# Moving the transposes of the next slot's gathered rows to the head of the step

## The chip, the cores and the metric

The kernel runs on one core of one Trainium2 chip. The time is device microseconds of one execution; of the kernel before there are three runs, with a median of 1021.27 us (1020.13 to 1027.28). One more execution was taken with the profiler, and all views of the profile are of that one.

## The reference

The input is 32 batches of 256 nodes with 256 features. A graph layer comes first: `rel = adj.T * (q k^T)`, each row divided by its norm, times `v`, added to `x`. Then a mixture of experts works on all 8192 tokens (each normalised row is a token):

```python
logits = xt @ Wg + bg
top_vals, top_idx = jax.lax.top_k(logits, 2)
top_probs = jax.nn.softmax(top_vals, axis=-1)
gate_w = zeros((T, 8)).at[arange(T)[:, None], top_idx].add(top_probs)
for each expert:
    h = jax.nn.silu(xt @ w1) * (xt @ w3)      # 256 -> 512
    y = y + g[:, None] * (h @ w2)             # 512 -> 256
```

The result is `x + y`, all in float32. The kernel computes each float32 product as three products of rounded halves ("hi" and "lo").

## The kernel before, in words

The first part (the graph layer, and the choice of experts) fills about a third of the span and is not changed. The second part does the experts. Tokens are sorted into **slots** of 128 rows that all go to one expert; there are 135 slots. Every slot passes these stations, and each name is a tile or a semaphore of the code:

- POOL **gathers** the slot's 128 rows from HBM: it copies the row numbers to `gather_id` (L627) and issues an indirect DMA into `xg` (L630), which has two buffers.
- PE **transposes** the rows, two 128x128 blocks (L1184, `transpose_x`), into one PSUM bank; ACT rounds that to `xgt_hi` (L753), DVE makes the rest `xgt_lo` (L1011). These two tiles have one buffer each.
- PE does twelve **up products** (512 columns each, L1037): six with w1, six with w3. ACT takes silu of the first sum into `h` (L767), DVE multiplies with the second (L1023).
- PE transposes `h`, four blocks (L1199); ACT makes `ht_hi` (L762), DVE `ht_lo` (L1019).
- PE does twelve **down products** (256 columns each); ACT scales them by the gate into `y` (L774, two buffers).
- POOL **adds** `y` to the output rows in HBM: it copies the row numbers to `scatter_id` (L639) and issues an indirect DMA that accumulates (L644).

The order of the work is the order in which each engine's program is written; no scheduler moves anything. Step s of the loop on PE does: the transposes of h of slot s-1, the up products of slot s, the transposes of the gathered rows of slot s+1, a load of a register with the place of that slot's weights (L1178), and the down products of slot s-1. ACT does in step s: `ht_hi` of s-1, silu of s, `xgt_hi` of s+1, `y` of s-1. DVE: `ht_lo` of s-1, the product `h` of s, `xgt_lo` of s+1. POOL: the gather of slot s+2, then the add of slot s-1. So on POOL the gather of slot k stands behind the add of slot k-4, and the add waits for `y` of that slot:

```python
if (s + 2).within(SLOTS):
    gather(s + 2)
if (s - 1).within(SLOTS):
    add(s - 1)
```

The first three steps and the last ones are written out; the rest run in loops of four steps (two on POOL).

Of the kernel before, what the change touches and what calls it, by code (L numbers as in the profile page):

```python
# [78 lines left out]
def wait(eng, sem, count):  # L79

    if isinstance(count, int):
        if count <= 0:
            return
    else:

        assert count.min_val > 0
    eng.wait_ge(sem, count)
# [8 lines left out]
def graph_and_experts(nc, x, adj, w_q, w_k, w_v, w_gate, b_gate, w_1, w_3, w_2, out):  # L96
# [8 lines left out]
    SLOTS = (TOP_K * TOKENS + EXPERTS * (P - 1)) // P  # L105
# [11 lines left out]
    with ctx:  # L117
        def sem(name):
            return ctx.enter_context(nc.semaphore(name))
# [262 lines left out]
        up3_done = sem("up3_done")  # L382
# [280 lines left out]
        def _(act):  # L663
# [86 lines left out]

            def transposed(s):
                wait(act, xgt_done, s.value(1, 1))
                act.copy(xgt_hi[:, :, :], xgt_ps).then_inc(xgthi_ready, 1)  # L753

            transposed(Index(0))

            def expert_step(s):
                d = s - 1
                if d.within(SLOTS):
                    wait(act, ht_done, d.value(1, 1))  # L760
                    wait(act, down_done, d.value())
                    act.copy(ht_hi[:, :, :], ht_ps).then_inc(hthi_ready, 1)  # L762
                if s.within(SLOTS):

                    wait(act, up1_done, s.value(1, 1))
                    wait(act, ht_done, s.value())
                    act.activation(h[:, :], up1_ps[:, :], ACT.Silu).then_inc(silu_ready, 1)  # L767
                if (s + 1).within(SLOTS):
                    transposed(s + 1)
                if d.within(SLOTS):  # L770

                    wait(act, down_done, d.value(1, 1))
                    wait(act, y_added, (d - 1).value(16))
                    act.activation(y[:, d.place(2), :], down_ps, ACT.Copy,  # L774
                                   scale=gates[:, bass.ds(d.value(), 1)]).then_inc(y_ready, 1)
                if s.i is None and s.base == 0:
                    act.wait_ge(byslot_done, 2)
                    act.copy(gates[:, P:SLOTS], byslot2_ps[1]).then_inc(gates_ready, 1)
                    act.wait_ge(gates_ready, 2)
# [253 lines left out]
        def _(pe):  # L1033
            def product(out_ps, left, right, first, last):

                for i, (a, b) in enumerate(((0, 0), (0, 1), (1, 0))):
                    mm = pe.matmul(out_ps, left[a], right[b], start=(first and i == 0), stop=(last and i == 2))  # L1037
                return mm
# [115 lines left out]
            def by_row(n, of, loaded, ps):  # L1154
                for j in range(len(tables)):
                    pe.wait_ge(loaded[j], 16)
                    for c in range(2):
                        mm = pe.matmul(ps[c], of[:, j, :, c], ident[0:n, 0:n],
                                       start=(j == 0), stop=(j == len(tables) - 1))
                mm.then_inc(byslot_done, 1)  # L1160
# [16 lines left out]
            def read_next(s):  # L1177
                pe.reg_load(next_at_w, weights_at[0:1, bass.ds(s.value(), 1)])  # L1178

            def transpose_x(s):  # L1180
                wait(pe, xg_loaded[s.place(2)], s.before(2) * 16 + 16)
                wait(pe, xgtlo_ready, s.value())
                for c in range(DC):
                    mm = pe.transpose(xgt_ps[:, c, :], xg[:, s.place(2), c * P:(c + 1) * P], ident[:, :])  # L1184
                mm.then_inc(xgt_done, 1)
# [5 lines left out]
            def expert_step(s):  # L1191
                d = s - 1
                pe.reg_mov(down_at_w, up_at_w)
                pe.reg_mov(up_at_w, next_at_w)
                if d.within(SLOTS):
                    wait(pe, h_ready, d.value(1, 1))
                    wait(pe, htlo_ready, d.value())
                    for c in range(HC):
                        mm = pe.transpose(ht_ps[:, c, :], h[:, c * P:(c + 1) * P], ident[:, :])  # L1199
                    mm.then_inc(ht_done, 1)  # L1200
                if s.within(SLOTS):
                    w = pe.snap(up_at_w, min_val=0, max_val=(EXPERTS - 1) * DC * HID)
                    wait(pe, xgtlo_ready, s.value(1, 1))
                    wait(pe, silu_ready, s.value())
                    for c in range(DC):
                        cols = bass.ds(w + c * HID, HID)
                        mm = product(up1_ps[:, :], (xgt_hi[:, c, :], xgt_lo[:, c, :]), (up_hi[:, cols], up_lo[:, cols]),
                                     c == 0, c == DC - 1)
                    mm.then_inc(up1_done, 1)
                    wait(pe, h_ready, s.value())  # L1210
                    for c in range(DC):
                        cols = bass.ds(w + (EXPERTS * WEIGHTS + c * HID), HID)
                        mm = product(up3_ps[:, :], (xgt_hi[:, c, :], xgt_lo[:, c, :]), (up_hi[:, cols], up_lo[:, cols]),
                                     c == 0, c == DC - 1)
                    mm.then_inc(up3_done, 1)
                if (s + 1).within(SLOTS):
                    transpose_x(s + 1)
                    read_next(s + 1)
                if s.i is None and s.base == 0:
                    pe.wait_ge(logit_ready, BATCHES)  # L1220
                    pe.wait_ge(gates_ready, 1)
                    by_row(S2, by_slot2, byslot2_loaded, byslot2_ps)
                if d.within(SLOTS):
                    w = pe.snap(down_at_w, min_val=0, max_val=(EXPERTS - 1) * HC * D)
                    if d.i is None and d.base == 0:
                        pe.wait_ge(down_lo_ready, EXPERTS)
                    wait(pe, htlo_ready, d.value(1, 1))
                    wait(pe, y_ready, d.value())
                    for c in range(HC):
                        cols = bass.ds(w + c * D, D)  # L1230
                        mm = product(down_ps, (ht_hi[:, c, :], ht_lo[:, c, :]), (w2_hi[:, cols], w2_lo[:, cols]),
                                     c == 0, c == HC - 1)
                    mm.then_inc(down_done, 1)

            expert_steps(pe, expert_step)


# [19 lines left out]
```

## Time and profile before

| | |
|---|---|
| time, median of three runs | 1021.27 us |
| profiled execution: span from first to last instruction | 1015.1 us |
| PE busy (matmul) | 951.1 us, 94% |
| POOL busy | 633.1 us, 62% |
| DVE, ACT busy | 503.2 us, 451.4 us |
| chain that ended last | DMA 37%, PE 26%, issue 18%, POOL 10% |
| mean granted clock of TensorE | 0.971 of full speed |

The profile gives no total time for the profiled execution beside its span; the median of the runs lies 6.2 us above the span. PE is the matmul engine, PEld its loads of weights. A PE that is shown as busy is not PE at its peak, since matmuls overlap and their ends are modelled; starts are the better guide. The clock is given in parts of full speed: 1.00 is 2.4 GHz, 0.50 is 1.2 GHz.

### The profile page before, as it was taken

What the parts mean: (1) busy time and instruction counts of PE and PEld (TensorE: products, weight loads), DVE (VectorE), ACT (ScalarE), POOL (GpSimd) and SP (SyncE); (2) the same over time, 40 slices, a digit from 0 to 9 for tenths busy, and PEclk for the clock granted to TensorE, in tenths of its full rate; (3) what the DMA queues carried; (4) which work ended last, traced back from release to release, by engine and by line L of the source; (5) the groups of instructions that cost most, each with busy time, mean ns of one, the idle gap of its engine ahead of it and who ended that gap; (6) DMA issues with size and microseconds to landing.
All of it is one profiled execution on the core that took longest, in us unless ns stands there. A gap on an engine that the chain in (4) does not pass through costs nothing.

```text
span 1015.1 us, 23772 instructions
## 1 busy us (share of the span) xinstructions
PE 951.1 (94%) x6302; PEld 857.3 (84%) x6303; DVE 503.2 (50%) x1660; ACT 451.4 (44%) x939; POOL 633.1 (62%) x853
## 2 busy tenths in 40 slices
PE   6999999999961799999999999999999999999995
PEld 5999899999951688888888888888888888888884
DVE  4788889898874333333333333333333333333331
ACT  3666666666642243433443333433334433433432
POOL 2277777778766466666566665666566666656663
PEclk9999999999975799999999999999999999999998
DMA  9833233323244133333333333333333333333332
GB/s 323 268 107 95 84 93 94 91 87 93 84 129 111 26 54 57 52 53 55 55 53 52 52 56 51 52 57 52 52 57 54 54 52 56 52 52 54 54 52 32
DMA packets 67419, 77.64 MB, mean 76 GB/s; under 512 B 11076, under 2 KB 58336, under 8 KB 67392
## 3 DMA queue, kind: packets, MB, share of 16 engines
q0 software_dynamic: 30336, 36.10, 22.0%
q1 hardware_dynamic: 37056, 41.21, 13.1%
q8 instruction: 13, 0.21, 0.1%
q14 instruction: 14, 0.11, 0.1%
HBM read 40.28 MB, written 37.00 MB: 76 GB/s over the span
## 4 chain that ended last, share of the span: by engine, by line
DMA 37%; PE 26%; issue 18%; POOL 10%; ACT 4%; DVE 2%; POOLq 2%; SPq 0%; DVEq 0%; ACTq 0%
DMA out<-y,scatter_id 31%; PE bank L1037 18%; ACT y L774 4%; DMA table<-entry,row_u 4%; POOL table L561 3%; PE bank L1137 3%; POOL xg L630 2%; POOL out L644 2%; PE bank L1199 1%; POOL gather_id L627 1%; DMA x_in<-in_x 1%; DMA xg<-tokens,gather_id 1%; PE bank L1127 1%; PE bank L1146 1%; POOL rstd L599 1%
## 5 line engine op out<-in xcount | busy, mean ns | idle before, releaser
L644 POOL DMA_INDIRECT out<-y,scatter_id x135 | 215.6, 1597 | 148.5 <-ACT y L774 118.1
L1037 PE MATMUL bank<-up_hi,xgt_hi 128*128 x540 | 223.6, 414 | 1.0 <-DVE xgt_lo L1011 1.0
L1037 PE MATMUL bank<-up_hi,xgt_lo 128*128 x540 | 213.4, 395 | 0.0
L1037 PE MATMUL bank<-up_lo,xgt_hi 128*128 x540 | 212.7, 394 | 0.0
L1019 DVE TENSOR_TENSOR ht_lo<-bank,ht_hi 128x512 fp32r<-128x512 f32 x135 | 93.4, 692 | 240.4 <-ACT ht_hi L762 240.4
L630 POOL DMA_INDIRECT xg<-tokens,gather_id x135 | 134.9, 999 | 116.1 <-POOL gather_id L627 109.9
L1023 DVE TENSOR_TENSOR h<-bank,h 128x512 f32<-128x512 f32 x135 | 93.4, 691 | 187.0 <-PE bank L1037 187.0
L1037 PE MATMUL bank<-w_hi,ht_hi 128*128 x540 | 163.8, 303 | 3.3 <-issue 1.8
L561 POOL DMA_INDIRECT table<-entry,row_u x128 | 140.1, 1095 | 41.5 <-issue 36.3
L1037 PE MATMUL bank<-w_hi,ht_lo 128*128 x540 | 152.7, 283 | 0.0
L1037 PE MATMUL bank<-w_lo,ht_hi 128*128 x540 | 152.5, 282 | 0.0
L774 ACT ACTIVATE y<-bank,gates 128x256 f32<-128x256 f32 x135 | 64.1, 475 | 171.0 <-DMA out<-y,scatter_id 150.8
L767 ACT ACTIVATE h<-bank 128x512 f32<-128x512 f32 x135 | 80.7, 598 | 97.7 <-PE bank L1037 97.7
L1037 PEld LDWEIGHTS bank<-up_hi,xgt_lo 128*128 128x128 f32 x540 | 102.2, 189 | 22.2
L1037 PEld LDWEIGHTS bank<-up_hi,xgt_hi 128*128 128x128 f32 x540 | 102.6, 190 | 18.7 <-issue 1.4
L1037 PEld LDWEIGHTS bank<-up_lo,xgt_hi 128*128 128x128 f32 x540 | 102.9, 190 | 17.9
L753 ACT CAST xgt_hi<-bank 128x256 fp32r<-128x256 f32 x135 | 50.5, 374 | 141.6 <-PE bank L1184 141.6
L1037 PEld LDWEIGHTS bank<-w_hi,ht_hi 128*128 128x128 f32 x540 | 103.0, 191 | 5.0 <-issue 4.9
L627 POOL COPY gather_id<-ids 128x1 uint32 (+1 forms) x135 | 99.9, 740 | 6.5 <-DVE ids L1001 6.5
L1037 PEld LDWEIGHTS bank<-w_lo,ht_hi 128*128 128x128 f32 x540 | 103.6, 192 | 0.0
L1037 PEld LDWEIGHTS bank<-w_hi,ht_lo 128*128 128x128 f32 x540 | 103.1, 191 | 0.0
L1199 PE MATMUL bank<-ident,h 128*128 128x128 f32 x540 | 81.1, 273 | 0.0
(142 smaller groups left out, 1829.8 us busy)
## 6 DMA issues: line engine op xcount, KB each, us to landing
x_in<-in_x SPq DMA_DIRECT2D x32, 256.0 KB, 3.4
up_raw<-in_w SPq DMA_DIRECT2D x16, 512.0 KB, 7.0
out<-x SPq DMA_DIRECT2D x32, 256.0 KB, 2.2
tokens<-xn SPq DMA_DIRECT2D x32, 256.0 KB, 4.2
w_raw<-in_w SPq DMA_DIRECT2D x8, 512.0 KB, 6.1
xg<-tokens,gather_id POOLq DMA_INDIRECT x135, 2.8
out<-y,scatter_id POOLq DMA_INDIRECT x135, 3.8
table<-blank SPq DMA_DIRECT2D x4, 520.0 KB, 6.5
```

The lines of the kernel that those rows point to most:

```text
L561: pool.indirect_dma_start(tables[j][:, :], bass.IndirectOffsetOnAxis(row_u[:, q, j:j + 1], 0), entry[:, q, kk, t, :], None).then_inc(entri ...
L627: pool.tensor_copy(gather_id[:, q:q + 1], ids[:, bass.ds(s.value(), 1)]).then_inc(gid_ready, 1)
L630: pool.indirect_dma_start(xg[:, q, :], None, tokens_dram[:, :], bass.IndirectOffsetOnAxis(gather_id[:, q:q + 1], 0)) \
L644: pool.indirect_dma_start(out[:, :], bass.IndirectOffsetOnAxis(scatter_id[:, q:q + 1], 0), y[:, q, :], None, compute_op=ALU.add).then_inc( ...
L753: act.copy(xgt_hi[:, :, :], xgt_ps).then_inc(xgthi_ready, 1)
L767: act.activation(h[:, :], up1_ps[:, :], ACT.Silu).then_inc(silu_ready, 1)
L774: act.activation(y[:, d.place(2), :], down_ps, ACT.Copy, scale=gates[:, bass.ds(d.value(), 1)]).then_inc(y_ready, 1)
L1019: dve.tensor_tensor(ht_lo[:, :, :], ht_ps, ht_hi[:, :, :], ALU.subtract).then_inc(htlo_ready, 1)
L1023: dve.tensor_tensor(h[:, :], up3_ps[:, :], h[:, :], ALU.mult).then_inc(h_ready, 1)
L1037: mm = pe.matmul(out_ps, left[a], right[b], start=(first and i == 0), stop=(last and i == 2))
L1137: mm = pe.matmul(mix_ps[:, t, :], rel[:, e, t * P:(t + 1) * P], v[:, e, :], start=(e == 0), stop=(e == NT - 1))
L1199: mm = pe.transpose(ht_ps[:, c, :], h[:, c * P:(c + 1) * P], ident[:, :])
```

## The change

Two things change. On PE the transposes of the next slot's gathered rows (and the register load behind them) move from between the up and the down products to the head of the step, ahead of the transposes of h. On ACT the rounding of these rows, `xgt_hi`, waits for one more semaphore, `up3_done`: the tile is still read by the up products of the current slot, which now come after the transposes.

```diff
             def transposed(s):
                 wait(act, xgt_done, s.value(1, 1))
+                wait(act, up3_done, s.value())
                 act.copy(xgt_hi[:, :, :], xgt_ps).then_inc(xgthi_ready, 1)
...
                 pe.reg_mov(up_at_w, next_at_w)
+                if (s + 1).within(SLOTS):
+                    transpose_x(s + 1)
+                    read_next(s + 1)
                 if d.within(SLOTS):
                     wait(pe, h_ready, d.value(1, 1))
                     wait(pe, htlo_ready, d.value())
...
                     mm.then_inc(up3_done, 1)
-                if (s + 1).within(SLOTS):
-                    transpose_x(s + 1)
-                    read_next(s + 1)
```

PE's order before, in a step of the rolled loop, from the last up product to the first down product (names in brackets are semaphores; `xg_loaded1` tells that the gather has landed):

```order
L1037 MATMUL bank<-up_hi,xgt_lo 128x512
L1184 MATMUL bank<-ident,xg 128x128 [waits xgtlo_ready,xg_loaded1]
L1184 MATMUL bank<-ident,xg 128x128
L1178 ISA
L1178 TENSOR_LOAD weights_at
L1037 ISA [waits y_ready,htlo_ready]
L1037 MATMUL bank<-w_hi,ht_hi 128x256
```

Here the wait for the gather of slot s+1 is met when all up products of slot s have been issued.

PE's order in the change, from the last down product of one step into the head of the next:

```order
L1038 MATMUL bank<-w_hi,ht_lo 128x256
L1194 ISA
L87 REGISTER_ALU [waits xg_loaded1]
L1185 MATMUL bank<-ident,xg 128x128 [waits xgtlo_ready]
L1185 MATMUL bank<-ident,xg 128x128
L1179 ISA
L1179 TENSOR_LOAD weights_at
L1203 MATMUL bank<-ident,h 128x128 [waits htlo_ready,h_ready]
L1203 MATMUL bank<-ident,h 128x128 x3
L1038 ISA [waits silu_ready,xgtlo_ready]
L1038 MATMUL bank<-up_hi,xgt_hi 128x512
```

The wait for the gather of slot s+1 has moved ahead of all twelve up products, with the register load behind it. POOL's order, where the gathers and the adds are issued, is the same in both kernels (one turn of its loop):

```order
L627 COPY gather_id<-ids 128x1
L630 DMA xg<-tokens,gather_id 128x256 [waits gid_ready]
L639 ISA [waits y_added]
L639 COPY scatter_id<-ids 128x1
L644 DMA out<-y,scatter_id 8320x256 [waits y_added,y_ready]
L627 ISA [waits xgt_done]
L627 COPY gather_id<-ids 128x1
L630 DMA xg<-tokens,gather_id 128x256 [waits gid_ready]
```

Each gather stands behind an add, which waits for `y_ready`; nothing moved here.

## Rows read from the trace of the kernel before

**Rows 1.** The page's first line.
```profile
span 1015.1 us, 23772 instructions
```

**Rows 2.** Busy time by stretch: us, PE, PEld, DVE, ACT, POOL, clock, DMA, GB/s.
```profile
355.50:990.20 634.70, 631.57 (x3891) 557.17 (x3889) 225.58 (x388) 251.12 (x519) 389.78 (x520) 1.00 0.33 54
```

**Rows 3.** Timeline, PE, one step: start, length, engine, line, operation, tiles, count.
```profile
603.77 0.28 PE L1037 MATMUL bank<-w_hi,ht_lo 128*128 x1
603.89 0.60 PE L1199 MATMUL bank<-ident,h 128*128 128x128 f32 x4
604.24 0.48 PE L1037 MATMUL bank<-up_hi,xgt_hi 128*128 x1
604.56 0.39 PE L1037 MATMUL bank<-up_lo,xgt_hi 128*128 x1
604.79 0.40 PE L1037 MATMUL bank<-up_hi,xgt_lo 128*128 x1
...
607.08 0.38 PE L1184 MATMUL bank<-ident,xg 128*128 128x128 f32 x2
607.22 0.36 PE L1037 MATMUL bank<-w_hi,ht_hi 128*128 x1
...
608.73 0.60 PE L1199 MATMUL bank<-ident,h 128*128 128x128 f32 x4
```

**Rows 4.** Timeline, POOL, the same step; in brackets idle time before, and releaser.
```profile
603.48 1.00 POOL L630 DMA_INDIRECT xg<-tokens,gather_id  x1 [0.90 <-POOL gather_id L627]
...
605.69 1.60 POOL L644 DMA_INDIRECT out<-y,scatter_id  x1 [1.01 <-ACT y L774]
...
608.38 1.00 POOL L630 DMA_INDIRECT xg<-tokens,gather_id  x1 [0.88 <-POOL gather_id L627]
```

**Rows 5.** The gathers' line, L630: issue to landing.
```profile
DMA to landing us min/median/max: 2.7/2.8/2.9
```

**Rows 6.** Timeline, the first add, the gather behind it, and PE's next step.
```profile
352.21 1.65 POOL L644 DMA_INDIRECT out<-y,scatter_id  x1 [5.00 <-ACT y L774]
...
354.89 1.00 POOL L630 DMA_INDIRECT xg<-tokens,gather_id  x1 [0.81 <-POOL gather_id L627]
...
355.54 0.60 PE L1199 MATMUL bank<-ident,h 128*128 128x128 f32 x4
```

**Rows 7.** Timeline, DVE and ACT, around the rows' split and the scaling.
```profile
602.43 0.69 DVE L1023 TENSOR_TENSOR h<-bank,h 128x512 f32<-128x512 f32 x1 [1.35 <-PE bank L1037]
...
602.65 0.37 ACT L753 CAST xgt_hi<-bank 128x256 fp32r<-128x256 f32 x1 [0.98 <-PE bank L1184]
...
604.25 0.47 ACT L774 ACTIVATE y<-bank,gates 128x256 f32<-128x256 f32 x1 [1.23 <-DMA out<-y,scatter_id]
```

**Rows 8.** Timeline, one gather that came late, and PE.
```profile
624.37 1.00 POOL L630 DMA_INDIRECT xg<-tokens,gather_id  x1 [2.25 <-DMA out<-y,scatter_id]
...
627.23 0.44 PE L1184 MATMUL bank<-ident,xg 128*128 128x128 f32 x2 [0.60 <-DMA xg<-tokens,gather_id]
627.97 0.38 PE L1037 MATMUL bank<-w_hi,ht_hi 128*128 x1 [0.31 <-issue]
```

**Rows 9.** Timeline, PE, where the experts' steps begin.
```profile
342.23 2.05 PE L1158 MATMUL bank<-ident,by_slot 7*128 7x7 f32 x16
...
345.09 0.63 PE L1037 MATMUL bank<-up_lo,xgt_hi 128*128 x1
345.52 0.63 PE L1037 MATMUL bank<-up_hi,xgt_lo 128*128 x1
```

**Rows 10.** Busy time by stretch (columns as in rows 2), for the clock.
```profile
342.00:344.60 2.60, 2.60 (x23) 2.41 (x22) 1.13 (x3) 0.54 (x2) 0.53 (x1) 1.00 0.17 50
344.80:348.10 3.30, 3.30 (x10) 2.53 (x9) 0.83 (x2) 1.18 (x2) 1.38 (x3) 0.50 0.13 35
348.20:351.60 3.40, 3.40 (x26) 3.09 (x25) 1.05 (x2) 1.08 (x3) 0.00 (x0) 1.00 0.01 5
...
1001.20:1003.20 2.00, 0.55 (x5) 0.31 (x3) 0.69 (x1) 1.02 (x2) 0.47 (x1) 1.00 0.13 19
```

## The prediction

> **What bounds the kernel now.** I read the page's first line for the span [rows 1], the busy time by stretch for the stage that the change touches [rows 2], then one step instruction by instruction on PE, POOL, DVE and ACT [rows 3, 4, 7], and last the few places where something like the changed kernel's behaviour already happens [rows 6, 8 to 10]. The experts' steps take 634.70 us of the span, and PE is busy in 631.57 us of them, at the full clock. A step is 4.84 us from one group of h transposes to the next (603.89 to 608.73 [rows 3]), and inside it PE starts one instruction after another without a pause. So PE bounds this stage, and what delays PE's stream delays the end.
>
> What matters is how close the gather comes. The gather that POOL starts at 603.48 [rows 4] lands 2.8 us later [rows 5], at 606.28; its rows are transposed at 607.08 [rows 3]. That it is this gather follows from counting: gather 4 starts at 354.89, behind the first add at 352.21 [rows 6], and POOL's program puts gather k behind the add of slot k-4. So the gather has 0.80 us to spare where its transposes stand now. The change moves them to the place of the h transposes, 603.89 in the same step: 3.19 us earlier, and 2.39 us before the landing.
>
> **The change part by part.**
>
> *The transposes and the group of six.* Nothing is removed: six transposes, 24 products and a register load per step stay. What could be saved is the turnaround behind a group of transposes: the first up product is followed after 0.32 us (604.24 to 604.56) where 0.23 is normal (604.56 to 604.79) [rows 3], so at most 0.09 us in 135 steps, 12 us; from below nothing, as the transposes themselves fill that time. I take 0.
>
> *The added wait on ACT.* `xgt_hi` now waits for the last up product of the current slot. DVE starts the product h at 602.43, which shows that the up products are done by then; the rounding started at 602.65 even before, behind the transposes [rows 7]. So the new wait ends earlier than the old one. Behind it on ACT stands only y, which starts at 604.25; the rest `xgt_lo` on DVE stands behind h (0.69 us) either way. Cost 0; were it late, the next group of six would wait.
>
> *The gather's wait on the transposes.* Moving them makes `xgt_done` come earlier for POOL. That gains nothing: a gather stands on POOL behind an add, which waits for y, and y for the down products.
>
> *The wait for the landing, now ahead of everything.* This is the term that decides. From the last down product of step s-2 to the transposes at the head of step s the chain is: product start 603.77 to y's start 604.25, 0.48; y 0.47; y's end 604.72 to the add's start 605.69, 0.97; the add's start to the next gather's start 608.38, 2.69 [rows 3, 4, 7]; landing 2.8 [rows 5]; landing to PE 0.06 (624.37 + 2.8 = 627.17 to 627.23 [rows 8]). Sum **7.47 us**. That a late gather does stop PE is seen at 627.23, where PE had been idle for it. Between the two ends lies one step of PE, 4.84 us. So PE stands idle about 2.5 us, and then everything behind moves.
>
> One chain serves two steps, so a **pair of steps** is the unit. After the release PE needs 4.72 us from the first transposes to the start of the last down product (603.89 to 608.73, less one product of 0.12, an estimate from the twelve between 607.22 and 608.73). Then the next chain of 7.47 begins. Counted from the last down product of step s-2, step s ends its own at 7.47 + 4.72 = 12.19 or later; the gather for step s+1 hangs on the last down product of step s-1, at 4.84, and lands at 4.84 + 7.47 = 12.31. So step s+1 waits 0.1 us or not at all, and the long stall comes at every second step.
>
> *The register load behind the stall.* While PE runs ahead, the load of the register hides in the queue. Behind a stall it does not: in the late case the first product came 0.74 us after the transposes (627.23 to 627.97 [rows 8]) where 0.14 is normal (607.08 to 607.22 [rows 3]). So 0.6 us at most, 0.3 at least if half is covered by the second transpose; I take 0.5 per stall.
>
> A pair is then 7.47 + 4.72 + 0.5 = 12.69 us instead of 2 x 4.84 = 9.68. From step 3 to step 133, where the rows of slots 4 to 134 are transposed, there are 65 pairs: 65 x 3.01 = 196 us. The first stall adds 354.89 + 2.8 less 355.54 [rows 6] = 2.15 us. Together **+198 us**: span 1213, and in terms of the runs' median, 6.2 us above the span, 1219 us.
>
> *The clock.* Per pair PE is now without products for 2.5 + 0.5 + six transposes (0.65 us, an estimate from the group of four, 604.33 less 603.89, and two more), about 3.6 us. Rows on both sides: from 1001.20 to 1003.20 PE did transposes and idled for 2.0 us, and the clock stayed at 1.00 (2.4 GHz); from 342.00 to 344.60 it did only small transposes (the sixteen at 342.23), and behind it the clock was at 0.50 (1.2 GHz) from 344.80 to 348.10, and at 1.00 from 348.20 on [rows 9, 10]. 3.6 us is past the second, so I expect a fall behind most stalls. One fall of 3.4 us costs 1.6 us: up products follow each other in 0.43 us (345.09 to 345.52 [rows 9]) and not 0.23, so 3.4 x (1 - 0.23/0.43) = 1.6. Bounds: no fall, 0; one behind each of 65 stalls, 104. I take three of four, **+78 us**.
>
> The Trainium skill, on "TensorE: Matmul & The Clock Gate", section "HAM oscillation — how this bites in real kernels", tells of a kernel whose short bursts of matmuls alternated with waits for a DMA, and which went back to half clock in each of these waits. By that the time here would be 1323 us, and without any fall 1219; the trace of before has no repeated stall that could tell.
>
> Sum: 1015.1 + 198 + 78 = 1291 us of span; 1021.27 + 276 = **1297 us** as the runs count it.
>
> **The rivals.**
> 1. *The stalls come, the clock holds.* For it: 2.0 us without a product did not lower the clock [rows 10]; late gathers on POOL may spread the idle time over both steps of a pair. Against it: 342.00 to 344.60. Time 1219 us.
> 2. *The clock never returns.* Each step then takes 4.84 x 0.43/0.23 = 9.0 us, more than the chain, so no stall is left and a pair is 18.1: 65 x 8.4 = +546, 1567 us. Against it: at 348.20 it came back after one stretch of products [rows 10].
> 3. *Faster: the gather is not held.* The place is POOL's queue between add and gather. If the gather's DMA landed by the start of the step, the stall would be gone, and the group of six could give its 12 us: 1009 us. It decides at 2.5 us earlier landing. Against it: 0.97 and 2.69 us of POOL's own work lie between y and the gather [rows 4], and nothing in POOL's order changes.
> 4. *No change.* The same, with nothing gained by the group: 1021 us.
>
> **How the numbers follow.** Stalls with a clock that falls behind most of them: 0.62, forecast 1297 us. Rival 1: 0.28. Rival 2: 0.04. Rival 3: 0.03; rival 4: 0.03. The forecast's own range is 1258 (half of the stalls with a fall, the register load at 0.3) to 1330 (each stall with a fall, and 0.1 us more register load). To leave out no more than 2 in 10 the range must take in most of rival 1; its lower end is 1219 less 13 (0.2 us less per pair) = 1206. So 1206 to 1330. About 1% is what a measurement of this kernel can tell from no change: slower 0.94, within 0.03, faster 0.03.
>
> **What would show it.** Right: PE's largest wait is that of the gathered rows' transposes for the DMA, some 65 times, 2.5 us each, every second step; the group of six starts 0.06 us after the landing; the register load leaves a gap between the rows' transposes and those of h; a pair of steps takes 12.7 us where the clock is at 1.00 and about 14.3 where it fell; the mean clock of the stage is below 1. The forecast is wrong if the stalls are shorter because POOL, waiting, answers y sooner than 0.97 us, if they spread evenly over all steps (then 1.2 us each, and probably no fall), or if the gather lands before PE asks.

## The result and the profile after

The change takes 1284.55 us (median of four runs, 1282.29 to 1285.47) against 1022.08 us (four runs as well): a ratio of 1.257 with a 95% interval of 1.2526 to 1.2619. The forecast was 1297 us, from 1206 to 1330. The profiled execution has a span of 1280.2 us, 265.1 more than before [rows 1].

The page's first lines, and the experts' stretch in the view of busy time (us; PE, PEld, DVE, ACT, POOL; clock; DMA; GB/s):

```profile
span 1280.2 us, 23875 instructions
...
PE 1068.4 (83%) x6302; PEld 924.5 (72%) x6303; DVE 499.7 (39%) x1660; ACT 464.7 (36%) x939; POOL 628.8 (49%) x853
...
355.50:1255.00 899.50, 751.40 (x3919) 627.34 (x3918) 223.98 (x392) 265.85 (x523) 391.75 (x525) 0.90 0.24 38
```

[rows 2] had PE busy in all but 3 us of its stretch, at clock 1.00. Now PE is busy in 751 of 900 us, and at a mean clock of 0.90. Whom PE waits for stands in the view of waits of the change, from 345 us on (engine and line, what it waited for: us in total, times, longest):

```profile
POOL out L644 <- ACT y L775: 384.0, 125, 6.9
...
PE bank L1185 <- DMA xg<-tokens,gather_id: 135.7, 66, 3.3
```

66 waits of 2.06 us in the mean, all for the landing of a gather; the whole line made 1.4 us before. POOL, in turn, waits for y, 384 us in all where it was 118 before. One pair of steps in PE's timeline of the change, the last down product of each step, and the groups of six:

```profile
705.09 0.43 PE L1185 MATMUL bank<-ident,xg 128*128 128x128 f32 x2 [2.04 <-DMA xg<-tokens,gather_id]
705.68 0.80 PE L1203 MATMUL bank<-ident,h 128*128 128x128 f32 x4 [0.16 <-issue]
...
711.81 0.29 PE L1038 MATMUL bank<-w_hi,ht_lo 128*128 x1
711.93 0.38 PE L1185 MATMUL bank<-ident,xg 128*128 128x128 f32 x2
712.33 0.63 PE L1203 MATMUL bank<-ident,h 128*128 128x128 f32 x4
...
716.87 0.28 PE L1038 MATMUL bank<-w_hi,ht_lo 128*128 x1
719.24 0.43 PE L1185 MATMUL bank<-ident,xg 128*128 128x128 f32 x2 [2.09 <-DMA xg<-tokens,gather_id]
```

The stall comes at 705.09 and 719.24 and not at 711.93, between them. What lies between the last down product of 711.81 and the release at 719.24 stands in the timelines of ACT and POOL:

```profile
712.30 0.48 ACT L775 ACTIVATE y<-bank,gates 128x256 f32<-128x256 f32 x1 [1.18 <-PE bank L1038]
...
713.68 1.60 POOL L644 DMA_INDIRECT out<-y,scatter_id  x1 [5.17 <-ACT y L775]
...
716.37 0.99 POOL L630 DMA_INDIRECT xg<-tokens,gather_id  x1 [0.88 <-POOL gather_id L627]
```

These rows answer to [rows 4, 7]: 0.49 to y, 0.48 for y, 0.90 to the add, 2.69 to the gather, 2.87 to PE: 7.43 us, where the prediction had 7.47. And the clock, busy time by stretch:

```profile
706.10:709.40 3.30, 3.30 (x10) 2.62 (x9) 0.69 (x1) 0.91 (x2) 1.51 (x4) 0.50 0.45 71
709.50:719.60 10.10, 8.00 (x49) 6.70 (x48) 2.74 (x5) 3.06 (x7) 3.88 (x5) 1.00 0.16 27
719.70:723.00 3.30, 3.08 (x10) 2.60 (x11) 0.69 (x1) 0.59 (x1) 2.01 (x4) 0.50 0.35 40
```

Within 1 us behind each of these two stalls the clock goes to 1.2 GHz and stays there for the first six to eight up products. In the clock's record 51 of the 65 pairs between two stalls hold such a stretch. The median pair takes 14.03 us with one and 12.57 without: **1.46 us per fall**.

### The profile page after: what moved, and what is told of

It is laid out like the page before. It is cut to its first block, busy times and chain, and to the rows that moved or that the text cites. A ratio compares the mean times of both kernels' runs of the same rounds, so it can differ in the third digit from the quotient of the medians.

```text
span 1280.2 us, 23875 instructions
## 1 busy us (share of the span) xinstructions
PE 1068.4 (83%) x6302; PEld 924.5 (72%) x6303; DVE 499.7 (39%) x1660; ACT 464.7 (36%) x939; POOL 628.8 (49%) x853
## 4 chain that ended last, share of the span: by engine, by line
PE 46%; DMA 20%; issue 15%; POOL 12%; ACT 3%; DVE 2%; POOLq 1%; ACTq 0%; SPq 0%; DVEq 0%
PE bank L1038 33%; DMA xg<-tokens,gather_id 15%; POOL out L644 8%; PE bank L1203 5%; DMA table<-entry,row_u 3%; PE bank L1185 3%; ACT y L775 3%; PE bank L1138 2%; POOL table L561 2%; DMA x_in<-in_x 1%; POOL gather_id L627 1%; DMA out<-y,scatter_id 1%; PE bank L1128 1%; PE bank L1147 1%; POOL rstd L599 1%
## 5 line engine op out<-in xcount | busy, mean ns | idle before, releaser
L1038 PE MATMUL bank<-up_hi,xgt_hi 128*128 x540 | 256.0, 474 | 0.0
L1038 PE MATMUL bank<-up_lo,xgt_hi 128*128 x540 | 235.0, 435 | 0.0
L1038 PE MATMUL bank<-up_hi,xgt_lo 128*128 x540 | 231.3, 428 | 0.0
L630 POOL DMA_INDIRECT xg<-tokens,gather_id x135 | 134.5, 996 | 116.1 <-POOL gather_id L627 109.9
L1185 PE MATMUL bank<-ident,xg 128*128 128x128 f32 x270 | 60.0, 307 | 142.9 <-DMA xg<-tokens,gather_id 142.9
L763 ACT CAST ht_hi<-bank 128x512 fp32r<-128x512 f32 x135 | 79.2, 587 | 216.5 <-PE bank L1203 216.5
L1185 PEld LDWEIGHTS bank<-ident,xg 128*128 128x128 f32 x270 | 31.4, 148 | 156.8 <-issue 144.9
L1038 PEld LDWEIGHTS bank<-up_hi,xgt_lo 128*128 128x128 f32 x540 | 116.8, 216 | 29.8
L1038 PEld LDWEIGHTS bank<-up_hi,xgt_hi 128*128 128x128 f32 x540 | 121.3, 225 | 22.0 <-issue 0.3
L1038 PEld LDWEIGHTS bank<-up_lo,xgt_hi 128*128 128x128 f32 x540 | 120.1, 222 | 21.5
L1203 PE MATMUL bank<-ident,h 128*128 128x128 f32 x540 | 104.4, 326 | 12.6 <-issue 9.1
```

Source lines behind the costliest of these rows:

```text
L630: pool.indirect_dma_start(xg[:, q, :], None, tokens_dram[:, :], bass.IndirectOffsetOnAxis(gather_id[:, q:q + 1], 0)) \
```

## The experiments

Times stand against runs of the kernel before on the same chip: 1021.08 us for runs 1, 2, 5 and 6, 1018.94 for runs 3, 4, 7 and 8, 1020.42 for run 9.

**1. The gather one step ahead on POOL, with the change.**

```diff
+            gather(Index(2))
             def expert_step(s):
...
-                if (s + 2).within(SLOTS):
-                    gather(s + 2)
+                if (s + 3).within(SLOTS):
+                    gather(s + 3)
```

> The change, with POOL's order altered as well: in step s POOL issues the gather of slot s+3 and not s+2, so that the gather of slot k stands behind the add of slot k-5. Theory (the chain from the add through the gather stops PE at every second step): the chain of 7.5 us now has two steps of PE, 9.7 us, to run in, so PE no longer waits for the gather, the clock stays at 1.00 and a step is 4.75 to 4.85 us; 1009 to 1025 us. Rival A (the added wait on ACT, or the transposes' own wait for the rows' split, holds PE): POOL's order changes nothing there, 1250 to 1285 us. Rival B (the gather is cured, but at the head of the step the split is just late): 0.1 to 0.3 us per step, 1035 to 1065 us.

Measured: 1047.98 us, ratio 1.0262 (1.0239 to 1.0284). The waits for the gather are gone, the clock is at 1.00, and 237 of the 263 us are gone with them: what stood ahead of the gather on POOL was the cause. Rival B's size came out, 0.20 us per step, though its mechanism did not, as run 3 shows. The timeline of this kernel at the head of a step, DVE's split of the rows and PE:

```profile
703.29 0.41 DVE L1013 TENSOR_TENSOR xgt_lo<-bank,xgt_hi 128x256 fp32r<-128x256 f32 x1
...
703.80 0.28 PE L1039 MATMUL bank<-w_hi,ht_lo 128*128 x1
703.92 0.38 PE L1186 MATMUL bank<-ident,xg 128*128 128x128 f32 x2
704.41 0.65 PE L1204 MATMUL bank<-ident,h 128*128 128x128 f32 x4
```

The rows' transposes follow the last product after 0.12 us, so they are not late. The h transposes come 0.49 us behind them here and 0.41 in the median step, where two transposes fill 0.22 (run 3).

**2. The kernel before with the gather one step ahead.** The same edit, PE's order untouched.

> The kernel before with the same alteration of POOL's order and nothing else. Theory: the gather had 0.8 us to spare in the kernel before and delayed PE only where POOL was late (one stop of 0.6 us was seen), so the time is the same, 1015 to 1023 us. If the gather held PE already in the kernel before, it gets faster by more than 1%, under 1010 us.

Measured: 1015.28 us, ratio 0.9936 (0.9913 to 0.9959): within the expected range, and yet a small gain. In the kernel before the mean step, from the h transposes of step 4 (360.39) to those of step 134 (996.53), is 4.893 us while the median is 4.847: some gathers came late [rows 8]. With the gather ahead the mean is 4.847 as well: 130 x 0.046 = 6.0 us, close to the 5.8 us measured. Busy time by stretch in this kernel, PE without a pause:

```profile
370.00:985.00 615.00, 615.00 (x3810) 545.47 (x3809) 220.95 (x381) 245.09 (x508) 379.06 (x507) 1.00 0.33 54
```

**3. Gather ahead, and the register load back at its old place.**

```diff
                 if (s + 1).within(SLOTS):
                     transpose_x(s + 1)
-                    read_next(s + 1)
...
                     mm.then_inc(up3_done, 1)
+                if (s + 1).within(SLOTS):
+                    read_next(s + 1)
```

> The change with the gather of slot s+3 issued in step s (as in the run with the gather ahead) and the register load back between the up and the down products. Theory: what was left in the run with the gather ahead (5.08 us per step against 4.85) is the register load, which PE's sequencer meets behind its late wait for the rows' split, so that rows' and h's transposes start 0.49 us apart and not 0.22. Without it the step is 4.80 to 4.87 us and the time 1010 to 1020 us, as of the kernel before with the gather ahead (1015 us). Rival (the late split itself holds PE, or the group of six is slow): 1040 to 1048 us.

Measured: 1013.98 us, ratio 0.9949 (0.9932 to 0.9967). PE's timeline:

```profile
707.23 0.28 PE L1039 MATMUL bank<-w_hi,ht_lo 128*128 x1
707.35 0.38 PE L1186 MATMUL bank<-ident,xg 128*128 128x128 f32 x2
707.57 0.60 PE L1203 MATMUL bank<-ident,h 128*128 128x128 f32 x4
```

0.22 us, as two transposes take. So what was left in run 1 was the register load between the two groups of transposes, not the split. PE's sequencer, which loads the register, shows it: below stand its operations of that line at the head of the step in run 1, and behind them the last load ahead of the rows above in run 3 (count, length in ns, first and last start in us):

```profile
L1180 PEldq FUSED_REGOPS  x1: 42/42/42, 703.8 to 703.8; - x1
L1180 PEldq TENSOR_LOAD <-weights_at x1: 308/308/308, 703.9 to 703.9; - x1
...
L1180 PEldq TENSOR_LOAD <-weights_at x1: 297/297/297, 703.7 to 703.7; - x1
```

In run 1 the load runs from 703.9 to 704.2, and the h transposes start behind it at 704.41. In run 3 it was over 3.5 us before the h transposes of 707.57. Why the sequencer comes to it so late in run 1 is read, not tried: ahead of it stands the wait for `xgt_lo`, and that tile is done at 703.70, 0.22 us before the transposes are due.

**4. As run 3, with the h transposes first in the group.**

> As the run before (gather of slot s+3 in step s, register load at its old place), but in the group of six the transposes of h come first and those of the rows second, so that the split has 0.43 us more time. If the split is just late, this is the faster of the two by up to 0.2 us per step, 27 us; if it has time enough, both are equal, 1010 to 1020 us. If a joint group saves what it was hoped to (0.09 us per step of turnaround), both are at 1005 to 1010 us.

Measured: 1012.46 us, ratio 0.9933 (0.992 to 0.9946). Equal to run 3, so the split has time enough in either order. And the joint group saves nothing: the median step is 4.85 us in both, as with the transposes apart (4.847, run 2).

**5. The change, with the register load alone put back.** The second half of run 3's edit, POOL as before.

> The change with the register load alone put back to its old place, between the up and the down products. Theory: behind each of the 67 stalls the load of 0.3 us and what follows it lie on the path, 0.3 to 0.5 us; without it a pair of steps is 12.1 to 12.3 us where the clock holds, so 20 to 33 us less, 1252 to 1265 us, if as many falls of the clock remain; fewer falls would make it less still. Rival (the load is hidden behind the transposes): 1284 us.

Measured: 1286.42 us, ratio 1.2603 (1.2566 to 1.2639): no gain. The theory's number was missed, and the rival's came out, though not its reason, as run 7 shows. The pairs did get shorter, from 14.03 to 13.69 us where the clock fell; but now it fell in 64 of 65 pairs. The mean clock says so (0.87; the change has 0.90). Busy time by stretch in this kernel, and PE's waits from 345 us on:

```profile
370.00:1255.00 885.00, 738.83 (x3865) 639.52 (x3864) 220.58 (x387) 261.56 (x515) 385.23 (x514) 0.87 0.23 38
...
PE bank L1185 <- DMA xg<-tokens,gather_id: 150.2, 66, 3.5
```

PE also stands longer at the gather here, 2.28 us in the mean and not 2.06. Whether the longer wait or the shorter pair brings the further falls, no run separates.

**6. The stalls filled with products.**

```diff
+                if s.base >= 3 and s.base % 2 == 1 and s.within(SLOTS - 2):
+                    for _ in range(8):
+                        pe.matmul(bank[5][:, :], w2_hi[:, 0:P], up_hi[:, 0:512], start=True, stop=True)
```

> The change with eight products of 512 columns, into a PSUM bank that nobody reads, put ahead of the rows' transposes in every second step, where PE stands idle for 2.0 us anyway (1.8 us at full clock). It adds work and takes no stall away. Theory (the stalls let the clock fall, and each fall costs 1.4 us of its pair: 14.03 against 12.58): the clock stays at 1.00, the stalls shrink to 0.2 us beside the fill, a pair is 12.6 us, and the time falls by 51 x 1.45 = 74 us to about 1210 us. Rival (the falls lie inside waits and cost nothing): 1284 us, or more by the added work.

Measured: 1209.61 us, ratio 1.1848 (1.181 to 1.1886). Adding 65 x 8 products made the kernel 75 us faster, the 74 us that the falls were priced at. PE's timeline, the fill and what is left of the stall, and busy time by stretch:

```profile
700.26 2.00 PE L1198 MATMUL bank<-up_hi,w_hi 128*128 128x512 f32 x8
702.54 0.43 PE L1185 MATMUL bank<-ident,xg 128*128 128x128 f32 x2 [0.28 <-DMA xg<-tokens,gather_id]
703.14 0.63 PE L1206 MATMUL bank<-ident,h 128*128 128x128 f32 x4 [0.16 <-issue]
...
370.00:1180.00 810.00, 778.68 (x4369) 645.12 (x4367) 220.54 (x386) 261.39 (x515) 385.26 (x516) 1.00 0.26 42
```

The clock stays at 1.00 in this stretch. The median pair is 12.5 us, as in the change where the clock did not fall, so the fill changed little else. Of the 263 us, 75 then belong to the clock and 188 to the rest: the stalls and the register load behind them.

**7. As run 6, with the register load put back.**

> The run with the filled stalls (1210 us, clock at 1.00), with the register load put back between the up and the down products. With the register load alone put back the time did not move (1286 us), and the trace shows 64 falls of the clock there against 51. Theory: the load did cost 0.35 us per pair, and more falls ate it; with the clock held a pair is 12.2 us and not 12.6, and the time 1184 to 1190 us. Rival (the load costs nothing behind the stall): 1210 us.

Measured: 1179.15 us, ratio 1.1557 (1.1532 to 1.1582): 30 us less than run 6. The theory had 20 to 26, so its direction held and its range was missed by 5 us. Busy time by stretch in this kernel, the clock held:

```profile
370.00:1150.00 780.00, 755.50 (x4344) 642.87 (x4344) 218.62 (x383) 259.67 (x511) 382.61 (x511) 1.00 0.26 43
```

With the clock held, the register load does cost time: 30 us over 65 pairs are 0.47 us each, and the median pair falls by 0.4, from 12.5 to 12.1. Run 5 had taken time off the path as well, and further falls gave it back.

**8. The add ahead of the gather in POOL's step.**

```diff
-                if (s + 2).within(SLOTS):
-                    gather(s + 2)
                 if (s - 1).within(SLOTS):
                     add(s - 1)
+                if (s + 2).within(SLOTS):
+                    gather(s + 2)
```

> The change with POOL's two jobs of a step in the other order: the add of slot s-1 first, then the gather of slot s+2, so that the gather of slot k stands behind the add of slot k-3 and not k-4. Theory: the same chain now has no step of PE to run in; PE stalls at every step for some 7 us, a step takes what a pair took, 12.6 us with the clock held and 14.0 with one fall, more if the clock stays low for longer: 1021 + 131 x (12.6 to 14.0 less 4.84) = 2040 to 2220 us, up to 2500 with longer low stretches. Rival (it is the DMA itself, or the place of the transposes on PE, and not what stands ahead of the gather on POOL): 1285 us, as in the change.

Measured: 2196.15 us (one run). PE's waits from 345 us on, and two steps of its timeline:

```profile
PE bank L1185 <- DMA xg<-tokens,gather_id: 933.2, 132, 8.5
...
1008.51 0.68 PE L1185 MATMUL bank<-ident,xg 128*128 128x128 f32 x2 [6.94 <-DMA xg<-tokens,gather_id]
...
1022.21 0.69 PE L1185 MATMUL bank<-ident,xg 128*128 128x128 f32 x2 [7.07 <-DMA xg<-tokens,gather_id]
```

A stall of 7 us at every step, 13.7 us from one to the next: the chain without a step of PE to hide in, as expected. The DMA and PE's order are those of the change, so neither makes the difference.

**9. The added wait alone, in the kernel before.**

```diff
                 wait(act, xgt_done, s.value(1, 1))
+                wait(act, up3_done, s.value())
```

> The kernel before with the added wait on ACT alone: the rows' rounding also waits for the last up product, the transposes stay where they were. Theory: there the transposes come after the up products anyway, so the wait is always met; 1015 to 1025 us, no change against the kernel before. Rival (the further semaphore costs ACT time that reaches PE): 0.05 us or more per step, over 1028 us.

Measured: 1018.7 us, ratio 0.9988 (0.9962 to 1.0014). No change.

## Why the prediction was right, and where its steps were off

- *What bounds, and how close the gather comes:* held. The gather had 0.8 us to spare; moved 3.2 us ahead, the transposes wait for it. Runs 1 and 8 move the gather by one add in either direction: the stalls vanish, or come at every step and last 7 us.
- *The chain of 7.47 us, at every second step:* held; 7.43 us in the pair shown.
- *The stall, 2.5 us each:* 2.06 in the mean. The step that runs beside the chain takes 5.06 us and not 4.84 (711.81 to 716.87), as it holds a register load of its own. And the profile counts the wait from the end of the last product, 0.28 behind its start. The chain sets the pair, so the time does not change by this.
- *The group of six, priced at 0:* held; runs 3 and 4 have the group and the step is not shorter.
- *The added wait, priced at 0:* held. Run 9 tries it alone, and runs 3 and 4 have it in its new place at 4.85 us per step. It does make the split just in time, and with that the register load behind the split's wait shows (run 1).
- *The register load:* the step is right, its place too narrow. I charged it behind a stall only, 0.5 us per pair. Run 7 gives 0.4 to 0.47 with the clock held. But run 1 shows that it costs 0.23 us per step even without any stall. In the change that part lies inside the chain, which hides the step between two stalls.
- *A pair without a fall, 12.69:* 12.57 measured, in 14 pairs.
- *The clock:* falls behind three of four stalls, 49 x 1.6 = 78 us forecast; 51 of 65 pairs at 1.46, 74 us; 75 us when the falls were prevented (run 6). The rows on both sides [rows 10], one where the clock held and one where it fell, pointed the right way. No row had shown a share, so that three of four came out so near is in part luck.
- *The base and the sum:* I took 9.68 us per pair from one clean step [rows 3]. With its late gathers the mean pair from step 4 to step 134 is 2 x 4.893 = 9.79 us in the kernel before, and 13.76 in the change, where four stalls last 2.9 to 3.3 us. That is 258 us over 65 pairs, and the forecast had 196 + 78 = 274: 7 us of the difference lie in the base, the others in the pair and the falls. The rest of the 265 us between the two traces is 2.9 in the first steps (2.15 forecast) and 3.9 ahead of the experts' part, where nothing was changed.
- *Of the Trainium skill's page "TensorE: Matmul & The Clock Gate", section "HAM oscillation — how this bites in real kernels":* the trace agrees in part. Bursts of products alternate with waits for a DMA here too, and half clock comes with the waits. But it came in 51 of 65 pairs (64 of 65 in run 5) and not in each, and the time is 1284.55 us and not 1323.
- *Rivals:* the clock that holds (1219 us) is what run 6 produced by its fill, 1210 us. The gather that is not held (1009 us) is what runs 3 and 4 built, 1014 and 1012 us.

What stays open: why the clock did not fall in 14 of the 65 pairs; and whether runs 3 and 4 gain anything over the kernel before that run 2 does not (0.9949 and 0.9933 against 0.9936). The intervals overlap, so probably not.

## What to carry to other kernels

Before a consumer is moved ahead, follow its operand back through the queue that issues the transfer: what counts is not the DMA's own time, 2.8 us here, but the instruction ahead of the issue on that queue and whom that one waits for, 7.4 us in all. When a transfer is needed earlier, its issue has to move too: one gather further ahead turned 26% slower into 2.6% slower, with the register load put back as well into 0.5% faster, and it gave 0.6% to the old order by itself. And when stalls let the clock fall, a saving elsewhere on the path may not show in the time until the clock is held.

## What the runs showed of the hardware that was not expected

- Work added to an idle PE paid: eight products per pair of steps, 2.0 us of PE, took 75 us off, and the clock stayed at 1.00 (run 6).
- The load of one register from SBUF (0.30 us on PE's sequencer) reached the path also without a stall, when it stood behind a wait that was met only 0.2 us before the transposes were due: 0.23 us per step (runs 1 and 3).
- With a pair of steps 0.34 us shorter and a wait 0.22 us longer the clock fell more often, in 64 of 65 pairs and not 51, and the total stayed the same (run 5).
